# Weight loads moved behind transposes, and the second source half's split behind the first ropes, in a four-layer attention kernel

### Which function is being tuned?

```python
x = x + L0_xattn(layernorm(x), ctx, ctx, positions, Wq, Wk, Wv, Wo)   # narrow, rope
x = x + L0_ffn(layernorm(x), ...)                                     # gated
x = x + L1_xattn(layernorm(x), ctx, ...)     # wide, keys from ctx and x, rms norm
x = x + L1_ffn(layernorm(x), ...)                                     # routed, low rank
x = x + L2_xattn(layernorm(x), ctx, ctx, ...)                         # narrow
x = x + L2_ffn(layernorm(x), ...)                                     # 8 experts, top 2
x = x + L3_xattn(layernorm(x), ctx, mask, ...)   # wide, keys from ctx, rms norm
x = x + L3_ffn(layernorm(x), ...)                                     # base + low rank experts

def attention(q, k, v):                      # per head
    return softmax(q @ k.T * scale + mask) @ v
```

### What was edited?

It does four things: in the second wide attention (n = 1) the weight load is issued after `turn_keys(n, s + 2)` instead of ahead of it; in both narrow attentions the two loads are issued one tile later; the second half of the source is loaded into the buffer of `probs` instead of `bd_lo`, and its low part is computed after the first tile's rope and low parts; GpSimd's clearing of constant buffers is split in two, `ones` ahead of the first half's split and `zeros` behind it, and the first tile's key rope goes ahead of its queries' low part.

```diff
 NARROW_LOADS = [{b: NUMBER[item] + 2 for item, b in t.items()} for t in (
-    {("w_out0", 0): 2, ("w_ffn0", 0): 4}, {("w_out2", 0): 2, ("w_ffn2", 0): 4})]
+    {("w_out0", 0): 3, ("w_ffn0", 0): 5}, {("w_out2", 0): 3, ("w_ffn2", 0): 5})]
...
-        ctx_raw = [t[:, :, :].rearrange("p a b -> p (a b)").bitcast(F32) for t in (bd_hi, bd_lo)]
+        ctx_raw = [bd_hi[...].bitcast(F32), probs[...]]
...
                 for s in range(UNITS):
                     turn_probs(n, s)
-                    for k in wide_loads(n, s):
-                        load_item(k)
+                    if n == 0:
+                        for k in wide_loads(n, s):
+                            load_item(k)
                     if s < UNITS - 2:
                         turn_keys(n, s + 2)
+                    if n == 1:
+                        for k in wide_loads(n, s):
+                            load_item(k)
...
             def narrow(n, rope):
                 if rope:
                     roped_q(0)
+                    roped_k(0)
                     q_lo(0)
-                    roped_k(0)
                     k_lo(0)
+                    ctx_low(1)
...
-            for h in range(2):
-                pool.wait_ge(ctx_hi_split, h + 1)
-                pool.tensor_tensor(ctxT_lo[...h...], ctx_raw[h]..., ctxT_hi[...h...], ALU.subtract).then_inc(ctx_split, 1)
-            pool.wait_ge(ctx_split, 2)
-            ones(0)
+            ones()
+            ctx_low(0)
+            pool.wait_ge(ctx_split, 1)
+            zeros(0)
             narrow(0, True)
...
             pool.wait_ge(w_y, UNITS)
-            ones(1)
+            ones()
+            zeros(1)
             narrow(1, False)
...
                 def soft(j):
                     act.wait_ge(ng_turned, J + 1)
+                    if J == 0:
+                        act.wait_ge(ctx_split, 2)
```

More of the change, by code:

```diff
@@ L283, in build @@
         qh_hi, qh_lo = bd_hi, bd_lo
-        ctx_raw = [t[:, :, :].rearrange("p a b -> p (a b)").bitcast(F32) for t in (bd_hi, bd_lo)]
+        ctx_raw = [bd_hi[:, :, :].rearrange("p a b -> p (a b)").bitcast(F32), probs[:, :, :].rearrange("p a b -> p (a b)")]
         rope_ab = sb("rope_ab", [2, D], F32)
@@ L581, in _, with ones @@
         def _(pool):
-            def ones(n):
+            def ones():
                 pool.memset(vn_hi[:, :, :, ND], 1.0)
@@ L586, in ones, with zeros @@
                 pool.memset(k_parts[:, :], 0.0).then_inc(nb_kzero, 1)
+            def zeros(n):
                 pool.wait_ge(ln_T, (4 * n + 1) * B)
@@ L590, in ones, with ctx_low @@
                 op.then_inc(n_consts, 1)
+            def ctx_low(h):
+                pool.wait_ge(ctx_hi_split, h + 1)
+                pool.tensor_tensor(ctxT_lo[:, :, h * 512:(h + 1) * 512], ctx_raw[h].rearrange("p (c t) -> p c t", c=DC),
+                                   ctxT_hi[:, :, h * 512:(h + 1) * 512], ALU.subtract).then_inc(ctx_split, 1)
             def roped_q(b):
@@ L660, in _ @@
             pool.memset(max_parts[:, :], 0.0)
-            for h in range(2):
-                pool.wait_ge(ctx_hi_split, h + 1)
-                pool.tensor_tensor(ctxT_lo[:, :, h * 512:(h + 1) * 512], ctx_raw[h].rearrange("p (c t) -> p c t", c=DC),
-                                   ctxT_hi[:, :, h * 512:(h + 1) * 512], ALU.subtract).then_inc(ctx_split, 1)
-            pool.wait_ge(ctx_split, 2)
-            ones(0)
+            ones()
+            ctx_low(0)
+            pool.wait_ge(ctx_split, 1)
+            zeros(0)
             narrow(0, True)
```

### What does the profiler show before the change?

One profiled execution on the slowest core, in us unless ns is written; L12 is line 12 of the kernel. 1 busy time (PEld: TensorE's weight loads), 2 busy tenths in 40 slices (PEclk: granted clock), 3 DMA queues, 4 the chain that ended last, 5 costly groups with the idle time before them and its releaser, 6 DMA issues.

```text
span 2189.3 us, 39908 instructions
## 1 busy us (share of the span) xinstructions
PE 2000.7 (91%) x13920; PEld 1149.2 (52%) x13920; DVE 1589.5 (73%) x4091; ACT 1336.2 (61%) x3897; POOL 204.1 (9%) x207
## 2 busy tenths in 40 slices
PE   3897999999999999999965898999899999999788
PEld 2554444466666666666632554444555555555444
DVE  6676555677777777777767667767788888988873
ACT  3665212287777777877742664435787787877621
POOL 3673000000000000000000552000000000000020
PEclk8999999999999999999998999999999999999989
DMA  5221111225445444444521330210233323333200
GB/s 210 64 55 15 58 58 42 74 59 112 91 85 96 107 80 92 109 83 76 100 58 41 71 64 20 78 67 31 56 69 79 88 70 85 77 71 85 61 6 39
DMA packets 318935, 157.65 MB, mean 72 GB/s; under 512 B 309648, under 2 KB 309648, under 8 KB 311312
## 3 DMA queue, kind: packets, MB, share of 16 engines
q1 hardware_dynamic: 318736, 155.09, 30.4%
HBM read 77.44 MB, written 2.10 MB: 36 GB/s over the span
## 4 chain that ended last, share of the span: by engine, by line
PE 74%; DVE 12%; DMA 5%; ACT 3%; SPq 2%; issue 2%; POOL 1%; DVEq 0%; ACTq 0%; POOLq 0%
PE bank L689 69%; DMA kT<-k 4%; DVE negmax_n L1905 1%; PE bank L781 1%; PE bank L797 1%; PE bank L798 1%; SPq L522 1%; DVE wa_lo L1731 1%; PE bank L1052 1%; DVE xnT_lo L1798 1%; ACT hid L1613 1%; SPq L518 1%; DVE hid L2206 1%; ACT probs L1572 1%; DVE xn L1787 1%
## 5 line engine op out<-in xcount | busy, mean ns | idle before, releaser
L689 PE MATMUL bank<-xnT_hi,wa_hi 128*128 128x512 f16 x736 | 279.3, 380 | 4.6 <-PE bank L689 1.8
L689 PE MATMUL bank<-xnT_hi,wa_lo 128*128 128x512 f16 x736 | 279.1, 379 | 0.0
L689 PE MATMUL bank<-xnT_lo,wa_hi 128*128 128x512 f16 x736 | 279.1, 379 | 0.0
L689 PE MATMUL bank<-wo_hi,oT_hi 128*128 128x512 f16 x576 | 219.8, 382 | 27.7 <-DVE oT_lo L2196 26.8
L2206 DVE SCALAR_TENSOR_TENSOR hid<-probs,inv_total,hid 128x256 f16<-128x256 f32 (+1 forms) x512 | 179.9, 413 | 81.6 <-ACT hid L1613 81.6
L689 PE MATMUL bank<-wo_lo,oT_hi 128*128 128x512 f16 x576 | 219.7, 381 | 0.0
L689 PE MATMUL bank<-wo_hi,oT_lo 128*128 128x512 f16 x576 | 219.7, 381 | 0.0
L689 PE MATMUL bank<-wa_hi,xnT_hi 128*128 128x512 f16 (+3 forms) x640 | 204.1, 324 | 6.4 <-DVE hid L1867 2.6
L689 PE MATMUL bank<-wa_lo,xnT_hi 128*128 128x512 f16 (+3 forms) x640 | 204.1, 324 | 0.0
L689 PE MATMUL bank<-wa_hi,xnT_lo 128*128 128x512 f16 (+3 forms) x640 | 203.8, 324 | 0.0
L1572 ACT ACTIVATE probs<-bank,negmax,rms_r 128x256 f32<-128x256 f32 x256 | 141.2, 562 | 94.6 <-DVE negmax L2162 94.6
(11 more groups left out here) (252 smaller groups left out, 4790.6 us busy)
## 6 DMA issues: line engine op xcount, KB each, us to landing
raw<-in_w_qkv_dram SPq DMA_DIRECT2D x18, 1536.0 KB, 6.8
raw<-in_w_out_dram SPq DMA_DIRECT2D x18, 1024.0 KB, 5.4
raw<-in_w_ffn_dram SPq DMA_DIRECT2D x15, 1024.0 KB, 4.9
pT<-hid SPq DMA_TRANSPOSE x256, 3.1
raw<-in_w_ffn0d_dram SPq DMA_DIRECT2D x7, 512.0 KB, 3.5
x<-in_x_dram SPq DMA_DIRECT2D x4, 512.0 KB, 5.5
expert_b<-in_expert_b_dram SPq DMA_DIRECT2D x1, 2048.0 KB, 9.6
kT<-k SPq DMA_TRANSPOSE x128, 2.4
```

The costliest lines, as they stand in the source:

```text
L689: mm = pe.matmul(dst, l, r, start=start and k == 0, stop=stop and k == n - 1)
```

### How long did it take before?

| What | Value |
|---|---|
| time, median of 3 (lowest, highest) | 2193.5 us (2190.6, 2198.8) |
| profiled execution: its own time, and its span | 2191.1 us, 2189.3 us |
| TensorE busy | 2000.7 us, 91% |
| VectorE, ScalarE, GpSimd busy | 73%, 61%, 9% |
| chain that ended last: TensorE, VectorE, DMA | 74%, 12%, 5% |
| of it, the DMA of `kT` | 4% |
| median landing: a load of w_qkv (1536 KB), of w_out (1024 KB) | 6.8 us, 5.4 us |
| median landing: a transpose of `pT`, of `kT` | 3.1 us, 2.4 us |

### Faster or slower?

Faster: a run takes 1.2% less time than it did.

The changed kernel takes 2165.9 us (median of 4 runs, 2161.0 to 2168.4) against 2193.4 us before: ratio 0.9878, 95% interval 0.9858 to 0.9898, so 22 to 31 us less. Timed again in a later set of runs it took 2163.6 us against 2192.3 us, ratio 0.987 (0.9851 to 0.989).

The account below looks back on a forecast made before the run. The prediction took TensorE to bound the second wide attention, where most of the change acts. Its terms, 21 + 3 + 3 = 27 us less, took 2193.5 to 2166.5 us; predicted 2167 us, range 2158 to 2181.

Parts of the forecast that it names:

- What bounds the stage: Second wide attention: TensorE bounds it at 8.01 us a unit; 52 units show 440.5 us against 416.5, 24 us excess.
- Why the transpose was late: Second wide attention: every fourth unit a load just ahead makes the keys' transpose land in up to 7.05 us, median 2.4.
- That the load finds room behind the keys' transpose: Second wide attention: probabilities' transposes, some 4 us behind the load, may land 3 us late; use some 7 us after start.
- 21 of 28 us: Second wide attention: gaps behind weight loads cost about 28 us, of which the new order was expected to save 21.
- a delay passed on: Second wide attention: load delays probabilities' transposes, these the keys'; all 15 gaps stay, 1 us more each, 2202 us; slower: 0.03.
- 3 us at the start: Kernel start: GpSimd's rope sum waits behind the second half's split and memsets; moving them shortens the chain to first scores 3 us.
- 3 us in the narrow attentions: Both narrow attentions: loads now follow the transposes they used to delay, 6.01 us on the chain; worth 3 us in both.
- the main term: Second wide attention: keys' transpose issued before the weight load lands before its use; 21 us less.

### Why was the prediction right?

2166.5 us was predicted, 2165.9 us measured. The main cause is the order on the queue in the second wide attention. With that order alone changed, the kernel took 2165.8 us against 2192.3 us before, 26.5 us less, where the whole change gave 28.8 us on the same chip (the same edit gave 18 us on another chip, 2172.5 us against 2190.9, so a single set of runs carries an error of several us); with everything but that order it took 2188.5 us against 2190.9 us, a ratio that can't be told from 1.

**What bounds the stage: right.** The prediction read that TensorE bounds the second wide attention at 8.01 us for a unit, and that every fourth unit paid for a weight load issued just ahead of the keys' transpose. In the traces TensorE waited 20.6 us for `kT` in 15 places before, and 2.1 us in two after, both in the attention's first units. The units then follow each other at 8.0 us: 56 of them take 447.0 us instead of 471.9. The price wasn't the same at all loads: the four units behind a load of w_qkv (1536 KB) lasted 34.0 to 37.1 us and those behind a smaller load 32.3 to 33.1, against 32.0, so six of the fifteen loads carried most of it.

**Why the transpose was late: right, and shown by size.** The keys' transpose waits for the bytes issued ahead of it. In the kernel before, the load issued at 1707.29 us landed at 1714.9 us and the transpose issued 0.7 us behind it at 1715.0; at all 15 loads the transpose landed 0.2 to 1.2 us after the load. With half of each load left out, and the old order, the longest landing of the keys' transpose fell from 7.2 to 4.5 us and the kernel took 2166.8 us in a single run, as fast as with the new order. The Trainium skill, in "DMA: Bandwidth & Descriptors", section "Queues, rings and completion order", says that each DMA engine takes the descriptors of one ring in their order; by that rule a transfer behind a 1.5 MB load has to start late, and the trace agrees.

**That the load finds room behind the keys' transpose: right, with less room than would be safe for more.** The prediction argued that the probabilities' transposes start some 4 us behind the load and may land 3 us late, which their use at the end of the unit covers. They start 3.0 to 4.2 us behind it, and the first one behind each load lands in 2.5 to 4.9 us, the same range as before the change; its median behind the loads of w_qkv rises from 2.7 to 3.9 us. TensorE waits no more for them than before, 1.7 us. With each load issued twice they landed in up to 10.0 us, TensorE waited 13.4 us for them, and the 56 units took 460.9 us. The longest landing, 10.0 us, cost 3.4 us of waiting, so the use comes some 6.6 us after the issue (an estimate from these two), near the 7 us that the prediction took. The room holds one load of 7 us and not two.

**21 of 28 us: too low.** The prediction held back a quarter of the excess for a delay passed on. The second wide attention became 25.8 us shorter between the two profiles: no new waits appeared. Of it 18.5 us are the waits for `kT`, and most of the rest is slower matmuls behind them, as the prediction had said: in the 56 units TensorE was busy 451.8 us before and 442.7 after, some 7 us of it for the same work. In four units with one load of w_qkv it was 33.8 and 32.0 us, with a granted clock of 0.95 and 1.00; behind four of the six waits for such a load the clock fell to half for some 3 us.

**3 us at the start: right in mechanism, 2 to 3 us in size.** With the second half's split moved behind them, the ropes' sum waits only for its input, and the first scores start at 45.1 to 46.0 us in the four profiles with the new start, at 47.9 to 48.1 us in the four with the old one. On average 2.4 us earlier, and nearly all of it is kept: the first transpose of the first wide attention's probabilities is issued at 462.4 us on average with the new start (462.0 to 463.3) and at 464.7 us with the old one (463.0 to 466.6). A single pair of profiles can't show that: the four of one kind differ by up to 3.6 us. In the timed runs these 2 us are inside the spread.

**3 us in the narrow attentions: wrong.** The step was that the 6.01 us landing on the chain at 162.68 us was a transpose delayed by a load. It wasn't: the last load ahead of it had been issued at 126.15 us. In the changed kernel the same transpose stands on the chain with 6.00 us, its nearest load 28 us earlier. Why it takes 6.0 us where the median of its kind is 4.4 stays open. The two transposes of the first narrow attention that did follow a load by 4 us landed in 4.5 and 4.4 us, so there was no delay to remove. In the second narrow attention one did suffer: 2.5 us behind a load it landed in 6.0 us, and without it in 5.5. Seven tiles there take 108.2 to 108.4 us with the later loads and 108.1 to 109.4 us without: 0.4 us on average. In the first narrow attention seven tiles take 121.3 us on average with the whole new start and later loads (120.6 to 122.7) and 121.0 without (119.3 to 122.8): no gain. The chain named a DMA, and the prediction took the cause from another stage without looking at what was issued ahead.

So the mechanism of the main term was right, but that 27 us agrees with the measured 27.6 to the microsecond is luck. Errors cancelled: 5 us too little for the wide attention, about 3 us too much for the narrow ones, and a little too much for the start; and the measured gain itself is known only to 22 to 31 us.

### What carries over to other kernels?

On a queue that carries both small transposes with a deadline and large loads without one, issue the load right behind the transfer with the least room, and count the room of the next one: how long after the load's issue its result is needed, against the load's landing (here 4.2 + 6.6 = 10.8 us, against 7 us for one load of w_qkv and 11 to 12 us for two). A stall of TensorE can cost more than its idle time, because the matmuls behind it may run at a lower clock: a wait of 2.3 us cost 4.1 us in all here, while waits under 1 us cost little more than themselves. A long DMA on the chain, like the transpose of 6.0 us here, is not by itself a delayed one: look at what was issued ahead of it on the same queue before taking a gain for it.

### What did the runs show of the hardware?

GpSimd's memsets slow VectorE. In the changed kernel `squares` is cleared beside the first normalisation of the kernel; the timeline there, before and then after:

```profile
16.62 1.00 DVE L1787 TENSOR_SCALAR xn<-x,mv,ln_r 128x512 f32<-128x512 f32 x2
17.32 1.94 PE L706 MATMUL bank<-const,xn 128*128 128x128 f32 x8 [17.32 <-DVE xn L1787]
```

```profile
16.56 1.10 POOL L590 MEMSET squares<- 128x1024 f16 x1
16.61 1.77 DVE L1802 TENSOR_SCALAR xn<-x,mv,ln_r 128x512 f32<-128x512 f32 x2
...
18.08 1.94 PE L719 MATMUL bank<-const,xn 128*128 128x128 f32 x8 [18.08 <-DVE xn L1802]
```

The two normalisations take 1.77 us instead of 1.00. All of it falls on the first one, beside the memset: 1.32 us instead of 0.55, in each of the four profiles with the new start against the four with the old one. TensorE's first work starts 0.76 us later. By the end of the first rope's products 0.25 us of that is left (35.40 us against 35.15), so about that much more might be gained with the memsets elsewhere, which wasn't tried. The Trainium skill, in "SBUF — State Buffer", section "Terms", says that the two engines share one pair of ports, which one of them holds for a whole instruction while the other is blocked; the trace agrees in that VectorE is held up, by 0.77 us beside a memset recorded with 1.10 us; that it stood still for the whole of the memset isn't shown, since its loss is the shorter of the two.

The granted clock of one stretch differs from run to run of one kernel: in the 25.3 us behind the last full units of the second wide attention it was 0.70 in one profile and 0.93 in another of a kernel with the same edit, with 5.5 us between them to the store of the output.
